# A chunked delta-rule recurrence: z in a PSUM bank, and the state added by an identity product

### Which function is being tuned?

```python
def step(St, inp):                       # one token, all heads; St: 16 x (128 x 128)
    kt, qt, vt, at, bt = inp
    Sk = einsum('bhij,bhj->bhi', St, kt)
    err = Sk - vt
    Sn = at[..., None] * St - (bt[..., None] * err)[..., None] * kt[:, :, None, :]
    ot = einsum('bhij,bhj->bhi', Sn, qt)
    return (Sn, ot)
_, outs = lax.scan(step, S0, (k, q, v, a, beta))
```

### What was edited?

`z` and `zq` keep their buffers, but `z` of the chunk at work now lives in PSUM: z_init writes it to `bank_k` (what was `bank_up`), the leaves and levels work on it there, and ScalarE copies it to SBUF at the end, for GpSimd. VectorE's `state_add` is gone: TensorE puts the old state into the bank by a product with the identity and accumulates the sum on it, and ScalarE scales out of the bank into the state. The parts of width 4 of the small levels move behind level 3, into `bank_p`. The scatters of the leaves come first, the semaphore is split in three, and each load waits for its own part.

```diff
@@ SyncE: grams_of
+                sp.wait_ge(leaf_spread.sem, leaf_spread.at(r, 16 * LEAF_PARTS))
+                if m is not None:
+                    sp.wait_ge(u_ready.sem, u_ready.at(m, 0))
+                sp.dma_start(leafm[c][:], flat(leaf_dram, 0, (0, P), (1, LM))).then_inc(leaf_in[c], 32)
...
-                sp.wait_ge(scattered.sem, scattered.at(r, 16 * SCATTERS))
+                sp.wait_ge(gram_spread.sem, gram_spread.at(r, 16 * GRAM_PARTS))
@@ TensorE
             def state_sum(m, g):
 
-                if g > 1:
-                    pe.wait_ge(s_ready.sem, s_ready.at(m, g - 1))
+                pe.wait_ge(st_scaled.sem, st_scaled.at(m, max(0, g - 1)))
+                pe.matmul(bank_z[g % 2][:], ident, st[:, g * 512:(g + 1) * 512], start=True, stop=False)
                 pe.matmul(bank_z[g % 2][:], utc[:, g * P:(g + 1) * P], kn[:, g * 512:(g + 1) * 512],
-                          start=True, stop=True).then_inc(s_mm.sem, 1)
+                          start=False, stop=True).then_inc(s_mm.sem, 1)
...
                     state_sum(m, 0)
                     state_sum(m, 1)
                     experts(q, b, c, 0)
+                    state_sum(m, 2)
 
                     level_turn(m, 1, u8[0], 1)
                     pe.wait_ge(gram_in[c], n * 32 + 32)
                     level_sum(m, 1, c, 0, 1)
-                    state_sum(m, 2)
                     state_sum(m, 3)
...
                     level_turn(m, 3, u8[1], 1)
                     level_sum(m, 3, c, 1, 1)
+                    fours_turn(m)
                     z_state(r, rc)
+                    small_sum(m, rc if b or c or q is not None else 0, 1)
@@ ScalarE
             def scale_state(m, c, g):
 
                 act.wait_ge(span_ready.sem, span_ready.at(m, 1))
-                act.wait_ge(s_ready.sem, s_ready.at(m, g + 1))
-                for h in range(4 * g, 4 * g + 4):
-                    own = st[:, h * D:(h + 1) * D]
-                    ins = act.activation(own, own, ACT.Identity, scale=tot[c][:, h:h + 1])
+                act.wait_ge(s_mm.sem, s_mm.at(m, g + 1))
+                for x in range(4):
+                    h = 4 * g + x
+                    ins = act.activation(st[:, h * D:(h + 1) * D], bank_z[g % 2][:, x * D:(x + 1) * D], ACT.Identity,
+                                         scale=tot[c][:, h:h + 1])
...
+            def z_copy(m, c):
+
+                act.wait_ge(wk_ready.sem, wk_ready.at(m, -1))
+                act.wait_ge(u_ready.sem, u_ready.at(m, 4))
+                copy(z[c][:], bank_k[:]).then_inc(zs_cp.sem, 1)
@@ VectorE
-                z3, zq3 = heads(z[c][:]), heads(zq[c][:])
+                z3, zq3 = heads(bank_k[:]), heads(zq[c][:])
...
-                def state_add(g):
-
-                    dve.wait_ge(s_mm.sem, s_mm.at(m, g + 1))
-                    dve.wait_ge(st_scaled.sem, st_scaled.at(m, 0))
-                    own = st[:, g * 512:(g + 1) * 512]
-                    add(own, own, bank_z[g % 2][:]).then_inc(s_ready.sem, 1)
-
-                dve.wait_ge(leaf_ready.sem, leaf_ready.at(m, 1))
                 leaf(0)
...
-                state_add(0)
-                state_add(1)
                 level_k(1, 8, 8)
...
-                mul(uc[:], z[c][:], sufc[c][:]).then_inc(u_ready.sem, 1)
+                mul(uc[:], bank_k[:], sufc[c][:]).then_inc(u_ready.sem, 1)
                 level_q(3, 8, 24)
+                fours(zq[rc][:], pre[4][last][:], m)
                 leaf_matrix(r, rc, n + c)
```

More of the change, by code:

```diff
@@ L461, in recurrence_phase @@
     bank_t, bank_c, bank_p = ps[2], ps[3], ps[4]
-    bank_gate, bank_up, bank_y = ps[5], ps[6], ps[7]
+    bank_gate, bank_k, bank_y = ps[5], ps[6], ps[7]
     COL, LM = [], 0
@@ L488, in recurrence_phase @@
     GRAM_OUT = 4
-    SCATTERS = 4 + 2 + 3 + 1 + (LEAF - 1)
+    LEAF_PARTS, GRAM_PARTS, GQ_PARTS = LEAF - 1, 4 + 2, 3 + 1
     with ExitStack() as ctx:
@@ L566, in recurrence_phase @@
         gram_out = counted("gram_out", 16 * GRAM_OUT)
-        scattered = counted("scattered", 16 * SCATTERS)
+        leaf_spread = counted("leaf_spread", 16 * LEAF_PARTS)
+        gram_spread = counted("gram_spread", 16 * GRAM_PARTS)
+        gq_spread = counted("gq_spread", 16 * GQ_PARTS)
         gram_in = [ctx.enter_context(nc.semaphore(f"gram_in{c}")) for c in range(2)]
@@ L577, in recurrence_phase @@
         z_ready = counted("z_ready", 2)
+        zs_cp = counted("zs_cp", 1)
         u_ready = counted("u_ready", 4)
@@ L706, in _, with diagonal @@
         def _(sp):
-            def diagonal(dst, base, first, m, x, pitch, step, n):
+            def diagonal(dst, base, first, m, x, pitch, step, n, spread):
                 sp.dma_start(flat(dst, base, (m * pitch + m, n), (pitch, m), (1, m)),
                              flat(gram_dram, first + x * CH + m, (step, n), (ROW, m), (1, m))
-                             ).then_inc(scattered.sem, 16)
+                             ).then_inc(spread.sem, 16)
             def grams_of(r, c, m=None, turns=None):
@@ L730, in grams_of @@
                                  flat(gram_dram, j * ROW + j + 1, (LEAF * (ROW + 1), NM), (1, n))
[L731 to L738, removed]
+                                 ).then_inc(leaf_spread.sem, 16)
                 with nc.allow_non_contiguous_dma(reason="single elements of a diagonal"):
@@ L741, in grams_of @@
                                  flat(gram_dram, (LEAF - 2) * (ROW + 1) + 1, (LEAF * (ROW + 1), NM), (1, 1))
-                                 ).then_inc(scattered.sem, 16)
+                                 ).then_inc(leaf_spread.sem, 16)
+                for o in range(2):
+                    for x in range(2):
+                        diagonal(g8_dram, (2 * o + x) * P, o * 16 * (ROW + 1), 8, x, 4 * P, HROW, H, gram_spread)
+                for x in range(2):
+                    diagonal(g16_dram, x * 2 * GP, 0, 16, x, 2 * P, HROW, H, gram_spread)
+                sp.wait_ge(leaf_spread.sem, leaf_spread.at(r, 16 * LEAF_PARTS))
+                if m is not None:
+                    sp.wait_ge(u_ready.sem, u_ready.at(m, 0))
+                sp.dma_start(leafm[c][:], flat(leaf_dram, 0, (0, P), (1, LM))).then_inc(leaf_in[c], 32)
+                for i, k in ((2, 4), (1, 2)):
+                    diagonal(gq_dram, i * 2 * GP, 0, k, 1, 2 * P, 2 * k * (ROW + 1), H * CH // (2 * k), gq_spread)
+                with nc.allow_non_contiguous_dma(reason="single elements of a diagonal"):
                     sp.dma_start(flat(gq_dram, 0, (2 * P + 1, HT // 2), (1, 1)),
                                  flat(gram_dram, CH + 1, (2 * (ROW + 1), HT // 2), (1, 1))
-                                 ).then_inc(scattered.sem, 16)
+                                 ).then_inc(gq_spread.sem, 16)
                     sp.dma_start(flat(kqd_dram, 0, (1, HT), (1, 1)),
-                                 flat(gram_dram, CH, (ROW + 1, HT), (1, 1))).then_inc(scattered.sem, 16)
-                sp.wait_ge(scattered.sem, scattered.at(r, 16 * SCATTERS))
+                                 flat(gram_dram, CH, (ROW + 1, HT), (1, 1))).then_inc(gq_spread.sem, 16)
+                sp.wait_ge(gram_spread.sem, gram_spread.at(r, 16 * GRAM_PARTS))
                 if m is not None:
-                    sp.wait_ge(u_ready.sem, u_ready.at(m, 0))
                     sp.wait_ge(c_mm.sem, c_mm.at(m, 0))
-                    sp.wait_ge(wk_ready.sem, wk_ready.at(m, 0))
-                sp.dma_start(leafm[c][:], flat(leaf_dram, 0, (0, P), (1, LM))).then_inc(leaf_in[c], 32)
                 sp.dma_start(gram[c][:, 0:4 * P], flat(g8_dram, 0, (4 * P, P), (1, 4 * P))).then_inc(gram_in[c], 16)
@@ L756, in grams_of @@
                              flat(g16_dram, 0, (2 * P, P), (GP, 4), (1, P))).then_inc(gram_in[c], 16)
+                sp.wait_ge(gq_spread.sem, gq_spread.at(r, 16 * GQ_PARTS))
+                if m is not None:
+                    sp.wait_ge(wk_ready.sem, wk_ready.at(m, 0))
                 sp.dma_start(kqd[c][:], flat(kqd_dram, 0, (0, P), (1, HT))).then_inc(kqd_in[c], 32)
@@ L763, in _ @@
             sp.sem_inc(gram_out.sem, gram_out.per)
-            sp.sem_inc(scattered.sem, scattered.per)
+            for s in (leaf_spread, gram_spread, gq_spread):
+                sp.sem_inc(s.sem, s.per)
             sp.wait_ge(zeros, 2)
@@ L906, in finish @@
                 pool.wait_ge(uts_mm.sem, uts_mm.at(m, 2))
-                pool.wait_ge(u_ready.sem, u_ready.at(m, 4))
+                pool.wait_ge(zs_cp.sem, zs_cp.at(m, 1))
                 pool.tensor_tensor(blocks(us[:, 0:256], 2), halves(z[c][:], 2, 0), blocks(suf[2][c][:], 2), ALU.mult)
@@ L1057, in state_sum @@
             def state_sum(m, g):
-                if g > 1:
-                    pe.wait_ge(s_ready.sem, s_ready.at(m, g - 1))
+                pe.wait_ge(st_scaled.sem, st_scaled.at(m, max(0, g - 1)))
+                pe.matmul(bank_z[g % 2][:], ident, st[:, g * 512:(g + 1) * 512], start=True, stop=False)
```

(90 more changed lines are left out.)

5 lines of the change are left out of this document (1 added, 4 removed).

### Where does the old version spend its time?

The page is one execution under the profiler, slowest core; times in us unless marked ns, Lnnn a source line. Parts: engine busy times, 40 slices in busy tenths (PEclk is TensorE's granted clock), DMA queues, the critical chain, the costliest instruction groups (busy, mean ns, idle before and its releaser), DMA issues. The chain is left out here.

```text
span 3686.9 us, 65550 instructions
## 1 busy us (share of the span) xinstructions
PE 2907.7 (79%) x17728; PEld 2290.9 (62%) x17728; DVE 2925.5 (79%) x7427; ACT 1565.4 (42%) x3670; POOL 1921.9 (52%) x2792
## 2 busy tenths in 40 slices
PE   6999998466677777787778777777777787777799
PEld 3888887344456666566566566656556665666466
DVE  3888887788888888787888788878788887888455
ACT  3666665233333333333334333333333333333465
POOL 1555555577756655555655446545454555555222
PEclk8999999677788888888888889888888878888899
DMA  8454454544455555555555555555555555555654
GB/s 320 147 171 147 138 171 146 150 115 119 126 182 155 158 142 141 156 169 154 155 145 147 162 153 148 143 155 141 141 146 153 176 149 156 141 145 170 213 191 137
DMA packets 545233, 578.23 MB, mean 157 GB/s; under 512 B 253440, under 2 KB 461568, under 8 KB 524288
## 3 DMA queue, kind: packets, MB, share of 16 engines
q1 hardware_dynamic: 472944, 307.07, 27.7%
q0 software_dynamic: 18528, 140.79, 13.3%
q10 hardware_dynamic: 53424, 126.51, 11.2%
HBM read 421.63 MB, written 156.84 MB: 157 GB/s over the span
## 5 line engine op out<-in xcount | busy, mean ns | idle before, releaser
L1372 DVE TENSOR_TENSOR z<-z,tmp 128x112 f32<-128x112 f32 (+8 forms) x1984 | 634.2, 320 | 71.8 <-DVE tmp L1369 3.5
L1369 DVE TENSOR_TENSOR tmp<-leafm,z 128x112 f32<-128x112 f32 (+6 forms) x1792 | 550.0, 307 | 79.2 <-issue 18.1
L414 DVE SCALAR_TENSOR_TENSOR st<-bank,cw,st 128x256 f32<-128x256 f32 x1152 | 463.0, 476 | 95.1 <-ACT st L380 95.1
L908 POOL TENSOR_TENSOR us<-z,suf 128x256 f32<-128x256 f32 x64 | 48.3, 754 | 702.2 <-DVE uc L1369 702.1
L1014 PE MATMUL bank<-cst,uc 128*128 128x128 f32 x512 | 125.4, 336 | 322.7 <-DVE uc L1369 322.7
L971 PEld LDWEIGHTS bank<-xn,wblk 128*112 128x112 f32 x2688 | 360.0, 198 | 29.7 <-issue 16.9
L345 PE MATMUL bank<-xn,w 128*128 x1536 | 358.8, 383 | 23.3 <-DVEq L400 23.3
L1061 PE MATMUL bank<-kn,utc 128*128 128x512 f32 x512 | 324.6, 769 | 51.9 <-DVE z L1428 51.8
L971 PE MATMUL bank<-xn,wblk 128*112 128x128 f32 x2688 | 359.6, 292 | 0.0
L821 POOL TENSOR_TENSOR decay<-decay,inb 128x64 f32<-128x64 f32 (+5 forms) x390 | 299.5, 768 | 115.2 <-DVE leafm L1369 89.6
L435 POOL TENSOR_TENSOR st<-st,sg 128x768 f32<-128x768 f32 x129 | 233.2, 1808 | 240.4 <-ACT sg L369 240.4
(11 more groups left out here) (175 smaller groups left out, 6053.1 us busy)
## 6 DMA issues: line engine op xcount, KB each, us to landing
spill<-st SPq DMA_DIRECT2D x136, 640.0 KB, 7.1
inb<-spill ACTq DMA_DIRECT2D x66, 1024.0 KB, 5.0
leafm<-leaf_dram SPq DMA_DIRECT2D x65, 896.0 KB
gram<-g_dram SPq DMA_DIRECT2D x130, 256.0 KB, 7.8
grams<-gq_dram SPq DMA_DIRECT2D x65, 384.0 KB
nb<-betas ACTq DMA_DIRECT2D x66, 256.0 KB, 5.5
ospill<-ob ACTq DMA_DIRECT2D x66, 256.0 KB, 2.4
kqd<-kqd_dram SPq DMA_DIRECT2D x65, 256.0 KB
```

Source lines behind the costliest of these rows:

```text
L414: ins = dve.scalar_tensor_tensor(out=acc, in0=taps_ps[h % 2][i][:, tap:tap + BLK].rearrange("p (c t) -> p c t", c=CPP), scalar=cw[:, w0:w0 ...
L1369: return dve.tensor_tensor(o, x, y, ALU.mult)
L1372: return dve.tensor_tensor(o, x, y, ALU.add)
```

### What were the times without the change?

| | before |
| --- | --- |
| time, median of 3 (lowest to highest) | 3719.63 us (3681.04 to 3721.76) |
| the profiled execution, its span | 3688.82 us, 3686.9 us |
| mean granted clock of TensorE, share of full speed | 0.863 |
| busy in the span: TensorE, VectorE, GpSimd, ScalarE | 79%, 79%, 52%, 42% |
| the stretch 1500 to 3300 us: TensorE, VectorE, GpSimd, ScalarE busy | 1393.94, 1492.47, 958.52, 670.61 us |

### Did it help?

New time over old: 0.968, so faster.

| | before | after |
| --- | --- | --- |
| time, median of four executions (lowest to highest) | 3714.8 us (3681.04 to 3721.76) | 3594.53 us (3560.03 to 3605.39) |
| ratio of the two | 1 | 0.968 (95% interval 0.959 to 0.977) |
| the profiled execution | 3688.82 us | 3601.13 us |
| its mean granted clock | 0.863 | 0.910 |

The account below looks back on a forecast made before the run. 64 chunks form one chain through VectorE, TensorE close behind; VectorE's 6 to 8 us a chunk, mostly offset by TensorE's added products, net about 1.5 us, 96 us in all: 3719.63 to about 3625 us, range 3510 to 3750 us.

Parts of the forecast that it names:

- a loss of 2.5 us in the first stretch: Up to level 1: three of four doubled sums stand ahead of its turn, so level 1 starts some 2.5 us later.
- gains of 1.5, 1 and 1.5 us in the others: Later three stretches of a chunk: about 1.5, 1 and 1.5 us kept, less an unknown price of writing z into PSUM.
- the wait for the leaf matrix: On VectorE: most of this wait, 1.5 us a chunk, goes since the load no longer waits for the other parts' scatters.
- the state additions: On VectorE: the change removes the four additions to the state, 2.5 us a chunk.
- the 2 to 4 us that were forecast: VectorE's leaves: with z in PSUM they lose a good part of their stretching beside GpSimd, some 2 to 4 us a chunk.
- TensorE's 4 us: On TensorE: four identity products of 128x512 add about 4 us a chunk.
- The strongest way to the other side: Writing PSUM delays 56 chained leaf operations by about 50 ns, 2.8 us a chunk; TensorE becomes the chain; slower over 2%: 0.20.

### Why the prediction came out as it did

The forecast was 3625 us, 1.5 us a chunk less; measured were 3594.53 us, and the profiled executions differ by 42.9 - 41.5 = 1.4 us a chunk. The direction held, and so did the main mechanism: VectorE's operations on z get shorter, and TensorE's additional work takes a part of it back. That the size came so close is in part luck, since the errors of the terms cancel. With a chunk cut at VectorE's first operation of level 1, of level 2, of level 3 and at the end of the next z, the forecast was a loss of 2.5 us in the first stretch and gains of 1.5, 1 and 1.5 us in the others; measured were a loss of 1.65 us and gains of 0.87, 1.81 and 0.37 us. Of the terms behind it, the wait for the leaf matrix had the wrong cause and the state additions brought nothing, and two effects were not in it.

**The main cause.** The 3.2% come from VectorE's chain, and above all from z lying in PSUM: with z in PSUM and the state added by VectorE as before, so without any identity product, the kernel took 0.960 of before; the same kernel with z in SBUF took 1.023. The chained additions on z no longer stretch beside GpSimd. Before, the one of 128x112 took 275 ns with GpSimd idle and 655 ns where GpSimd worked for over half of its time; after, it took 282 ns in both cases, and its mean fell from 455 to 282 ns. The 56 chained operations together went from 18.4 to 13.8 us a chunk (the sum of their times in the four stretches, overlap taken out), more than the 2 to 4 us that were forecast. The Trainium skill, page "SBUF — State Buffer", section "Who interferes with whom", says that a VectorE instruction with two SBUF inputs contends with a GpSimd instruction that reads SBUF, and that one with at most one SBUF input does not, outside VectorE's 2-port modes. The traces agree with the Trainium skill here (0.77 us in SBUF and 0.27 us in PSUM for 128x96, beside GpSimd). With z put back into SBUF and the identity products kept, the kernel took 0.982 of before instead of 0.968.

VectorE's work fell by 7.1 us a chunk (35.5 to 28.5 us), but only 1.4 us of it came off the time; its idle time rose from 7.4 to 13.1 us a chunk. How much of the gain is z's depends on what stands beside it: in the profiled executions the move of z was worth 3.6 us a chunk where VectorE adds the state (44.54 to 40.96 us) and 0.6 us where TensorE does (42.15 to 41.51 us). z in PSUM without the smaller rearrangements is not shown by any run.

**The state additions taken off VectorE, 2.5 us.** They went, but the two stretches that held them did not get shorter by it. With z in PSUM these took 9.30 and 7.21 us with the additions on VectorE, and 11.46 and 8.44 us with the identity products in their place; with z in SBUF 10.72 and 8.73 us against 11.03 and 9.14 us. Most of what moving the state to TensorE did win lies ahead of level 3, some 2.3 us with z in either place (10.01 to 7.66 us, 10.49 to 8.23 us). There ScalarE scales the state earlier, and TensorE's wait for it went from 92.9 and 93.8 us in 1750 us to none. That this wait is the cause is read from the traces; no run moved the scaling alone. On the whole the step was worth 1.023 against 0.982 with z in SBUF, and nothing with z in PSUM (0.960 against 0.968, the intervals overlap), as the first two stretches lose to the identity products most of what z in PSUM won there: run and thrown away, these lengthened them by 1.2 and 1.4 us.

**The wait for the leaf matrix, 1.5 us: this step failed.** The forecast gave its end to the load that no longer waits for the other scatters. The wait did vanish, from 62.0 us in 1800 us to none in 1750 us, but with the transfers in their old order, all loads behind all scatters, the kernel was as fast (0.964) and the wait was 11.7 us. The earlier load was worth nothing that can be measured. The traces show why the wait stays short with the old order as well: counted from z being ready, SyncE issued the load at 25.5 us of the chunk before, at 21.8 us with the old order in the changed kernel, and at 15.1 us in the changed kernel itself (means), and VectorE is ready for it at some 34 to 35 us in all three. With the old order the gram matrices were written out 1.9 us sooner in the chunk than before (0.9 us before z is ready instead of 0.9 us after). Why they come sooner was not settled.

**TensorE's 4 us and the late level 1.** The forecast had level 1 start 2.5 us later, because three of the four doubled sums (an identity product and a state sum each) stand ahead of it. It started 1.65 us later, and VectorE waits there for the silu of an expert that is queued behind two of those sums: 4.2 us a chunk, against 0.7 us before. With the additions on VectorE, no identity products and one sum less ahead of level 1, it still waited 3.2 us for it, so that the expert's own time takes most of the first leaf's gain. Identity products that were run and thrown away cost 153.6 us, 2.4 us a chunk, so their price is real. Putting the third sum behind level 1 again did not help: 0.988, because the turned k, and through ScalarE's order the copy for level 2, came later.

**Gains of the other stretches.** Forecast were 1.5, 1 and 1.5 us; measured 0.87, 1.81 and 0.37 us. The forecast gave no price to the parts of width 4, which moved from the third stretch into the last: they are 1.3 us of VectorE's work a chunk there. In the last stretch, with the leaf matrix, the result and the start of z, VectorE works almost without a break (12.8 of 13.95 us), so that its work sets it. A part of that work still stretches, as both operands of it are in SBUF: the addition of 128x256 to zq took 427 ns with GpSimd idle and 778 ns beside it.

**What was not in the forecast.** TensorE's busy time a chunk rose by 0.4 us only (33.2 to 33.6 us in like stretches), though it had some 4 us more to do. The granted clock of the last stretch rose from 0.72 to 0.91, and two kinds of products that stand there took 456 instead of 622 ns and 296 instead of 330 ns. Before, TensorE waited 50.3 us in 1750 us for the late scaling of the state; after, it does not. In the kernel with the additions on VectorE, where that wait is longer (92.9 us), the clock of that stretch was 0.58. The clock goes with that wait in these kernels; that the wait alone sets it is not shown.

**The strongest way to the other side** was that each of the 56 chained operations costs 50 ns more in PSUM, and 3800 us. That price is not there. With GpSimd idle, the additions of 128x112 took 282 ns in PSUM and 275 ns in SBUF, and the multiplications of that form, which read z and write to SBUF, 270 ns with z in PSUM and 275 ns with z in SBUF. The Trainium skill, page "VectorE: DVE Perf Modes", in its section on the TRN2 errata, gives VectorE 120 fixed cycles for an operation from PSUM to SBUF and 58 for one from SBUF to SBUF, at 0.96 GHz. Worked out from that page of the Trainium skill, an estimate, that is 65 ns an operation and 3.6 us a chunk. The traces differ from the Trainium skill for these operations, and they decide.

### What carries over to other kernels?

Small chained VectorE operations beside a busy GpSimd are worth moving so that they have one SBUF operand only; look for the same shape at two speeds in the timeline before counting on it. The gains of two changes need not add up: here the identity products on TensorE took back, in the first two stretches, most of what z in PSUM had won there, so count by stretch what the next engine in the chain allows. And work moved onto TensorE or ScalarE is paid where it stands in their order: ask which later item (here an expert's silu, the turned k) is queued behind it.

### What did the runs show of the hardware that was not expected?

- Additions from PSUM to PSUM on VectorE were nearly as quick as in SBUF with GpSimd idle: 282 against 275 ns for 128x112, 183 against 186 ns for 128x16.
- The same 32 products with the state took 3.68 us and 6.93 us in two kernels. The stretch of the slow ones had a granted clock of 0.52, near the lower level of 1.2 GHz, and TensorE had idled 3.04 us and then worked in short pieces before it.
- TensorE's additional products did not bring a higher clock by themselves: with them run and thrown away the last stretch had 0.60, without them 0.58, and 0.91 where the scaling no longer held TensorE up.
